# Row maxima turned by a plain fp32r product with minus the identity in a decoder layer

**Profile.** The page is one execution under the profiler, slowest core; times in us unless marked ns, Lnnn a source line. Parts: engine busy times, 40 slices in busy tenths (PEclk is TensorE's granted clock), DMA queues, the critical chain, the costliest instruction groups (busy, mean ns, idle before and its releaser), DMA issues.

```text
span 253.9 us, 6125 instructions; the slowest of 8 cores (250.9 to 253.9 us)
## 1 busy us (share of the span) xinstructions
PE 235.6 (93%) x2595; PEld 195.1 (77%) x2595; DVE 145.8 (57%) x291; ACT 113.5 (45%) x180; POOL 151.1 (60%) x81
## 2 busy tenths in 40 slices
PE   2679999999999999999999999999999999989994
PEld 2669998887888767678999887778776667868783
DVE  2673754756667763255654564756765327999322
ACT  2364352346655544423268717776666662010000
POOL 4279854076499930304339999888988995050500
PEclk9979999999999999999999999999999999999999
DMA  6999606850222020007980258222207020000022
GB/s 146 333 333 318 210 28 221 266 200 8 86 83 85 8 79 1 3 0 228 304 286 14 69 187 328 83 85 83 86 3 252 0 85 0 3 0 0 0 84 84
DMA packets 9119, 29.66 MB, mean 117 GB/s; under 512 B 1146, under 2 KB 1540, under 8 KB 9092
## 3 DMA queue, kind: packets, MB, share of 16 engines
q1 hardware_dynamic: 8496, 28.22, 34.2%
q10 hardware_dynamic: 596, 1.05, 1.1%
HBM read 28.22 MB, written 1.05 MB: 115 GB/s over the span
## 4 chain that ended last, share of the span: by engine, by line
PE 75%; DVE 11%; ACT 5%; issue 3%; DMA 3%; POOL 1%; SPq 0%; DVEq 0%; ACTq 0%
PE acc L843 12%; PE acc L1018 10%; PE acc L845 10%; PE acc L844 10%; PE heads L959 6%; PE heads L1003 6%; PE heads L845 3%; PE heads L843 3%; PE heads L844 3%; DMA xres<-in_x 3%; DVE mx L770 2%; ACT probs_a L540 2%; PE heads L872 2%; PE acc L973 2%; ACT probs_b L540 2%
## 5 line engine op out<-in xcount | busy, mean ns | idle before, releaser
L362 POOL TENSOR_TENSOR w_lo<-w_raw,w_hi 128x1024 fp32r<-128x1024 f32 x43 | 102.9, 2411 | 66.2 <-ACT w_hi L500 66.2
L500 ACT ACTIVATE w_hi<-w_raw 128x1024 fp32r<-128x1024 f32 x43 | 44.3, 1057 | 2.9 <-POOL w_raw L451 2.1
L770 DVE TENSOR_REDUCE mx<-heads 128x4 f32<-128x1024 f32 (+1 forms) x32 | 33.5, 1088 | 17.6 <-PE heads L959 9.5
L843 PE MATMUL acc<-ht_hi,w_hi 128*128 128x256 f32 x144 | 43.3, 301 | 0.0
L844 PE MATMUL acc<-ht_hi,w_lo 128*128 128x256 f32 x144 | 40.6, 282 | 0.0
L845 PE MATMUL acc<-ht_lo,w_hi 128*128 128x256 f32 x144 | 40.5, 282 | 0.0
L843 PEld LDWEIGHTS acc<-ht_hi,w_hi 128*128 128x128 f32 x144 | 27.3, 190 | 4.5 <-issue 3.3
L844 PEld LDWEIGHTS acc<-ht_hi,w_lo 128*128 128x128 f32 x144 | 27.4, 190 | 0.2
L845 PEld LDWEIGHTS acc<-ht_lo,w_hi 128*128 128x128 f32 x144 | 27.4, 190 | 0.0
L540 ACT ACTIVATE probs_a<-heads 128x1024 f32<-128x1024 f32 (+1 forms) x16 | 13.8, 916 | 18.8 <-PE heads L1009 13.1
L540 ACT ACTIVATE probs_b<-heads 128x1024 f32<-128x1024 f32 (+1 forms) x16 | 13.8, 916 | 11.4 <-PE heads L1009 7.7
(11 more groups left out here) (212 smaller groups left out, 486.5 us busy)
## 6 DMA issues: line engine op xcount, KB each, us to landing
w_raw<-in_chunks SPq DMA_DIRECT2D x43, 512.0 KB, 5.4
xres<-in_x SPq DMA_DIRECT2D x4, 256.0 KB, 4.7
c_raw_lo<-in_ctx SPq DMA_DIRECT2D x2, 512.0 KB, 7.8
out_x<-xres ACTq DMA_DIRECT2D x4, 256.0 KB, 2.6
bo_sb<-in_bo SPq DMA_DIRECT2D x1, 512.0 KB, 6.2
c_raw_hi<-in_chunks SPq DMA_DIRECT2D x1, 512.0 KB, 7.1
c_raw_lo<-in_chunks SPq DMA_DIRECT2D x1, 512.0 KB, 7.9
h_raw_hi<-in_chunks SPq DMA_DIRECT2D x1, 512.0 KB, 5.6
```

Of the source, the lines that this page charges most:

```text
L362: tensor_tensor(lo, raw_place(c), hi.bitcast(FP32), ALU.subtract).then_inc(lo_split[PLACE[c]], 1)
L500: return nc.scalar.activation(dst, src, ACT.Copy)
L770: nc.vector.reduce_max(mx[n % 2][:, qt, :].rearrange("p (g d) -> p g d", d=HD)[:, :, 0], by_block_of_heads[:, :, qt, 0:nk], AX.X).then_inc ...
L843: high = nc.tensor.matmul(dst, left[0], right[0], start=first, stop=False)
```

**Old kernel.**

| what | before |
|---|---|
| time, median of 2 runs | 255.0 us (254.34 to 255.66) |
| the profiled execution: its time | 255.7 us |
| its span, slowest core | 253.9 us |
| spans of the 8 cores | 250.9 to 253.9 us |
| TensorE busy | 235.6 us (93%) |
| VectorE busy | 145.8 us (57%) |
| ScalarE busy | 113.5 us (45%) |
| GpSimd busy | 151.1 us (60%) |
| chain that ended last, by engine | TensorE 75%, VectorE 11%, ScalarE 5% |
| chain, line 973 (the maxima turned, banks `acc`) | 2% |

**Task.**

```python
def _L0_attn_ref(x, Wq, Wk, Wv, Wo):          # 32 query heads, 8 key heads, head size 32
    ...
    scores = jnp.einsum('bkgqd,bkmd->bkgqm', qg, k) / np.sqrt(HEAD_DIM)
    scores = jnp.where(causal, scores, -jnp.inf)
    attn = jax.nn.softmax(scores, axis=-1)
    out = jnp.einsum('bkgqm,bkmd->bkgqd', attn, v)
    ...
x = x + _L0_attn_ref(_layernorm(x, axis=-1), L0_attn_Wq, L0_attn_Wk, L0_attn_Wv, L0_attn_Wo)
x = x + _L0_xattn_ref(_layernorm(x, axis=-1), ctx_4096, ctx_4096, ...)
x = x + _L0_ffn_ref(_layernorm(x, axis=-1), L0_ffn_weight, L0_ffn_weight_scale)
```

**Modification.**

`mx` becomes fp32r, so that the maxima are rounded when VectorE writes them. TensorE multiplies them with minus the identity, in fp32r and without the transposing mode, and VectorE copies the product out without a factor. GpSimd makes the constant `minus_r`.

```diff
-CONSTS = 11
+CONSTS = 12
...
+        minus_r = sb("minus_r", [P, P], FP32R)
...
-        mx = [sb(f"mx{i}", [P, TT, P], FP32) for i in range(2)]
+        mx = [sb(f"mx{i}", [P, TT, P], FP32R) for i in range(2)]
...
+            step(nc.gpsimd.tensor_scalar(minus_r[:, :], ident[:, :], -1.0, None, ALU.mult))
...
-                        nc.vector.tensor_scalar(mneg[n % 2][:, :], turned_bank(attn, k[0]), -1.0, None, ALU.mult).then_inc(neg_done, 1)
+                        nc.vector.tensor_copy(mneg[n % 2][:, :], turned_bank(attn, k[0])).then_inc(neg_done, 1)
...
-                cleared = nc.vector.memset(mx[i][:, :, :], 0.0)
+                cleared = nc.vector.memset(mx[i][:, :, :].bitcast(FP32), 0.0)
...
-                    last = nc.tensor.transpose(turned_bank(attn, u)[:, tt * P:(tt + 1) * P], mx[n % 2][:, tt, :], ident[:, :])
+                    last = nc.tensor.matmul(turned_bank(attn, u)[:, tt * P:(tt + 1) * P], mx[n % 2][:, tt, :], minus_r[:, :],
+                                            start=True, stop=True)
```

**Outcome.** The edit hardly moved the run time (-0.43%).

| | before | after |
|---|---|---|
| time, median | 256.11 us (42 runs) | 255.38 us (43 runs) |
| ratio after / before | | 0.9957, 95% interval 0.9942 to 0.9972 |
| the profiled execution: its time | 255.7 us | 256.17 us |
| its span, slowest core | 253.9 us | 254.3 us |
| TensorE busy | 235.6 us | 235.3 us |

The changed kernel is faster by 0.4%, 1.1 us by the ratio. The two profiled executions do not show the gain: their spans go the other way, and in both the slowest core is one whose mean granted clock is 0.993. The gain has to be looked for in parts of the trace and in the other executions, each of which lists the span and the granted clock of its eight cores.

A forecast was written before the change was run, and what follows sets the result against it. TensorE was taken to bound the kernel where the change acts. The pair's 0 to 0.6 us more, with VectorE's copy and GpSimd's constant mostly or wholly in slack, summed to 0 to +0.6 us; forecast 255.0 us, range 253.8 to 256.4 us.

The forecast's parts named there:

- The sum: Whole kernel: pair of maxima products 0 to 0.6 us more, with the later TensorE start taken up by slack.
- the opening: Before TensorE's first product: GpSimd's extra constant, estimated at 0.3 us, is taken up by 2.15 us of slack after the warm-up.
- the price of the product: Second attention, maxima pair: 0.13 us per fp32r product, pair 0.26 us against 0.22, 0.6 us more over sixteen units.
- lower bound: Maxima pair: were the product bound by its columns alone, the pair takes 0.14 us and the kernel wins 1.3 us.
- The turn: Second attention: the maxima pair holds the chain 0.22 us, once for each of sixteen units of heads, about 3.5 us in all.
- The copy on VectorE: Copy out of the turned maxima: keeps its shape and mostly has a whole score product of slack.
- The rival: Maxima pair at 0.52 us, sixteen pairs add 4.8 us, kernel 259.8 us; chance of slower by over 2%: 0.03.

**Why the prediction was wrong.**

The prediction was 255.0 us, no change within 2%, with a range of 253.8 to 256.4 us. The new median, 255.38 us, lies in the range, and the time is within 2% as forecast. That is partly luck: the range was drawn around 255.0 us, the median of two executions of the kernel before, which over 42 executions is 256.11. The sum said 0 to 0.6 us slower, but the kernel is faster by 1.1 us, ratio 0.9957 with an interval of 0.9942 to 0.9972 that excludes no change. Two steps of it failed.

**The main cause: the opening, which had been booked as free.** The kernel became faster mainly because the extra constant moves TensorE's first product from 4.75 to 5.37 us, and with this later start fewer cores run a part of the opening at half the clock: 9% in place of 27%. The prediction had said of the extra GpSimd constant that TensorE's later start would be taken up by 2.15 us of slack between the opening warm-up and the transpositions of x. The slack was there, and the delay, 0.62 us where 0.3 us had been guessed, did not lengthen the path: the cores that did not fall have a mean span of 251.8 us with and without the constant alone. What was missed is that this idle time has a price of its own: about a quarter of the cores (127 of 472) came out of the opening with their clock down to 1.2 GHz for a few us, most of them (9 of 11 in the traces) after a second idle time of 1.6 us before the second tile of x. Such a core ends 2.3 us later (mean spans of 254.0 and 251.8 us), and the time is that of the slowest of eight. Starting the same 62 products 0.62 us later closes part of the gap. The constant alone, with the old products, took the time to 0.9961 (0.9936 to 0.9986) of before; the new products with the old start gave 0.9994 (0.9968 to 1.0020). With the start kept late and 11 products taken from the warm-up 44% of the cores fell and the kernel was slower than before (1.0027). With the constant made twice 1% fell and it ran at 0.9948. So about 0.8 us of the 1.1 us comes from a delay and has nothing to do with the maxima.

Which property of the opening decides is only partly settled. The start does not decide by itself, as the short warm-up with the late start shows. The end does not either: a warm-up of 73 products with the early start left 24% of the cores fallen and the time where it was (0.9991), although eleven products at 56 ns should end it as late as the constant does (an estimate). In the 64 traced cores no core fell that waited less than 1.0 us for the first transposition, and 8 of the 15 cores whose clock had risen by 8.7 us fell against 3 of the other 49. With the late starts the clock rose at 8.1 us at the earliest, with the early one at 7.4. That the later start works by preventing such early rises is argued, not shown.

**The smaller cause: the price of the product.** The prediction expected the pair of products that turns a unit's maxima to cost as much as before or more. It read 0.13 us for an fp32r product of 128 columns from the score products of the causal attention, where 128 and 256 columns cost nearly the same, and so expected a pair of 0.22 to 0.26 us. The pair now holds the chain of waits for 0.17 us. The products of the causal attention have 32 rows, each brings its own weights, and four work at once, so their cost at 128 columns proved no measure for a product of full height; which of these differences makes the price was not tested. In the turn of the maxima the second product starts 60 ns after the first (108 ns in the transposing fp32 mode). Part of it goes back where the next weights follow, since the product behind the pair starts 114 to 120 ns after it in place of 109, and the load of the maxima takes 191 ns in place of 140: the pair with what follows costs 365 ns for 393 in the causal attention and 391 for 434 in the other. That the load causes the loss is argued, not shown. Over the kernel it is 0.4 us, in every core of the trace and in the spans of the cores that did not fall (251.49 against 251.85 us, both with TensorE's start at 5.98 us). The new products alone, with the old start, gave 251.3 against 251.8 us in such cores. The prediction had a gain as its lower bound, 1.3 us were the product bound by its columns, and leaned to the other end. That the measured 1.1 us lies near this is a coincidence, as most of it has the other cause.

**What held.** The turn is on the chain once for each unit, and only as long as the products take. The copy on VectorE takes 0.42 us with and without the factor and was never waited for but in the last unit of each attention. The rival, an fp32r product at twice 0.13 us, did not come.

**What to carry to other kernels.**

Idle time of TensorE between a warm-up and the first real work isn't free even where nothing waits for TensorE: read the granted clock of every core in several executions, and place the warm-up so that it ends when the data come. Here that was a later start with the full number of products; fewer products did harm, and more products from the early start did not help. When a change to a kernel on eight cores also moves when TensorE starts, test that move alone before crediting the rest of it. The price of a product is best read from products of the same height and the same supply of weights, by the distance of their starts.

**What the runs showed of the hardware.**

One and the same instruction, line 651 (`xn`, VectorE, 128x1024), takes 0.81 us or 2.85 us in one core of before (duration ns minimum/median/maximum, first and last start us):

```profile
L651 DVE TENSOR_SCALAR xn<-xres,mv,rstd x4: 811/812/2854, 11.0 to 127.7; 128x1024 f32<-128x1024 f32 x4
```

The timelines of two cores of before show what lies beside it. First the core with the long one, then one with two short ones:

```profile
11.01 3.58 DVE L651 TENSOR_SCALAR xn<-xres,mv,rstd 128x1024 f32<-128x1024 f32 x2
11.42 5.40 POOL L362 TENSOR_TENSOR w_lo<-w_raw,w_hi 128x1024 fp32r<-128x1024 f32 x2 [6.71 <-ACT w_hi L500]
```

```profile
11.35 1.53 DVE L651 TENSOR_SCALAR xn<-xres,mv,rstd 128x1024 f32<-128x1024 f32 x2
12.24 7.57 POOL L362 TENSOR_TENSOR w_lo<-w_raw,w_hi 128x1024 fp32r<-128x1024 f32 x3 [7.55 <-ACT w_hi L500]
```

Where GpSimd's first split starts 0.4 us into the pair, before the second tile's turn, that tile waits 2.04 us longer, and this is the 1.61 us of idle TensorE before the second eight transpositions. Where it starts 0.9 us in, both tiles go through. All 64 traced cores keep this order: where the first split starts up to 0.75 us behind the first of the two instructions (40 cores), the second takes 2.85 to 2.94 us, and where it starts 0.81 us behind or later (24 cores), it takes 0.80 to 0.81 us. The Trainium skill, page "SBUF — State Buffer", section "Who interferes with whom", says that VectorE's tensor_scalar in a two-port mode and GpSimd exclude each other for a whole instruction, in order of issue; the traces agree with that, and no run here moved the split to show it.

A delay of TensorE's start by 0.62 us, in a place with slack, made this kernel 0.4% faster, and one of 1.25 us made it 0.5% faster.
